# Split weights: the lower halves by TensorE and ScalarE instead of GpSimd

### Which function is being tuned?

```python
D = _pairwise_euclidean(small, large)
...
    r = d_ij + jnp.minimum(jnp.minimum(up, left), diag)
...
i_idx, j_idx, valid = _backtrack(R, T_small, T_large)
...
x = x + _L0_xattn_ref(ctx_1024, _layernorm(x))
x = x + _L0_attn_ref(_layernorm(x), W_in, ...)
x = x + _L0_ffn_ref(_layernorm(x), ...)
```

### What does the change do?

GpSimd builds a second constant, minus the identity, and no longer subtracts. For each piece TensorE adds two f32 products into one of two PSUM banks, identity times raw and minus identity times the upper half, and ScalarE copies the bank into the lower half before it stores it. A new semaphore tells ScalarE that a bank is complete; TensorE waits for the copy of two pieces earlier before it writes the bank again. TensorE's wait for all upper halves becomes one wait per piece.

```diff
@@
         ident = sb("ident", [P, P])
+        nident = sb("nident", [P, P])
@@
+            def piece_bank(i):
+
+                if i == IN_PIECES:
+                    return bank[6 + i % 2][:, 0:KC * REST].rearrange("p (c n) -> p c n", c=KC)
+                return bank[6 + i % 2][:, :]
@@ gpsimd
+                    ch.link(pool.memset(nident[:, :], 0.0))
+                    ch.link(pool.affine_select(out=nident[:, :], in_=nident[:, :], compare_op=ALU.not_equal,
+                                               fill=-1.0, base=0, pattern=[[-1, P]], channel_multiplier=1))
@@
-                    for i in range(PIECES):
-                        raw_piece, upper, lower = piece_views(i)
-                        pool.wait_ge(w_upper, i + 1)
-                        if i >= 2:
-
-                            pool.wait_ge(half_out[i % 2], 16 * total(stores, i - 2, 2))
-                        pool.tensor_tensor(lower, raw_piece, upper.bitcast(F32), ALU.subtract).then_inc(w_lower, 1)
@@ scalar
+                    def lower_piece(i):
+                        raw_piece, upper, lower = piece_views(i)
+                        act.wait_ge(w_diff, i + 1)
+                        if i >= 2:
+                            act.wait_ge(half_out[i % 2], 16 * total(stores, i - 2, 2))
+                        act.activation(lower, piece_bank(i), ACT.Copy).then_inc(w_lower, 1)
@@
                         if i:
+                            lower_piece(i - 1)
                             store_piece(i - 1)
@@ tensor
-                    pe.wait_ge(w_upper, PIECES)
+                    pe.wait_ge(s_const, 1)
+                    for i in range(PIECES):
+                        raw_piece, upper, _ = piece_views(i)
+                        pe.wait_ge(w_upper, i + 1)
+                        if i >= 2:
+                            pe.wait_ge(w_lower, i - 1)
+                        pe.matmul(piece_bank(i), lhsT=ident[:, :], rhs=raw_piece, start=True, stop=False)
+                        pe.matmul(piece_bank(i), lhsT=nident[:, :], rhs=upper.bitcast(F32), start=False,
+                                  stop=True).then_inc(w_diff, 1)
                     pe.wait_ge(dve_done, path_near)
                     keep_warm(pe, 24)
```

More of the change, by code:

```diff
@@ L163, in perceiver @@
         w_lower = sem("w_lower")
+        w_diff = sem("w_diff")
         dist_in = [sem(f"dist_in{q}") for q in range(4)]
```

### What did one profiled run look like?

One profiled execution on the slowest core, in us unless ns is written; L12 is line 12 of the kernel. 1 busy time (PEld: TensorE's weight loads), 2 busy tenths in 40 slices (PEclk: granted clock), 3 DMA queues, 4 the chain that ended last, 5 costly groups with the idle time before them and its releaser, 6 DMA issues.

```text
span 968.6 us, 16698 instructions
## 1 busy us (share of the span) xinstructions
PE 734.4 (76%) x5582; PEld 589.0 (61%) x5582; DVE 727.8 (75%) x1692; ACT 350.1 (36%) x634; POOL 473.7 (49%) x395
## 2 busy tenths in 40 slices
PE   4990000000799999997999989889998987999897
PEld 3770000000577887786888768668886776888676
DVE  5555999999669887739888755898884669888634
ACT  3662111000044444334444414444441354444223
POOL 3003324000027998215799812459993135999513
PEclk9996555555989999879999988999998799999989
DMA  5549857100621111014111201321110011111002
GB/s 182 182 146 226 222 128 244 55 14 0 230 75 45 45 44 67 1 34 151 45 45 45 67 3 34 120 66 45 45 59 22 23 44 55 45 45 67 1 23 66
DMA packets 79459, 73.92 MB, mean 76 GB/s; under 512 B 23177, under 2 KB 62098, under 8 KB 79250
## 3 DMA queue, kind: packets, MB, share of 16 engines
q1 hardware_dynamic: 62018, 57.21, 19.7%
q10 hardware_dynamic: 17360, 15.63, 5.2%
HBM read 58.48 MB, written 13.11 MB: 74 GB/s over the span
## 4 chain that ended last, share of the span: by engine, by line
PE 54%; issue 8%; DVE 8%; POOL 2%; DMA 1%; ACT 1%; SPq 0%; DVEq 0%; POOLq 0%; ACTq 0%
PE bank L941 12%; PE bank L889 8%; PE bank L890 8%; PE bank L891 8%; PE bank L995 4%; PE bank L967 3%; PE bank L980 2%; DVE d_acc L1366 2%; PE bank L204 2%; PE bank L1073 1%; DVE X L1472 1%; PE bank L914 1%; PE bank L1078 1%; PE bank L1075 1%; PE bank L1074 1%
## 5 line engine op out<-in xcount | busy, mean ns | idle before, releaser
L1366 DVE SCALAR_TENSOR_TENSOR d_acc<-bank,cw,d_acc 128x504 f32<-128x504 f32 (+2 forms) x192 | 140.9, 734 | 57.8 <-ACT d_acc L1135 53.1
L204 PE MATMUL bank<-w_in,later 128*128 128x512 f32 x178 | 49.0, 420 | 167.1 <-DVE junk L581 167.1
L204 PEld LDWEIGHTS bank<-w_in,later 128*128 128x128 f32 x178 | 34.7, 200 | 176.9 <-issue 169.3
L1254 POOL TENSOR_TENSOR d_hh_low<-d_th,d_hh_up 128x256 fp32r<-128x256 f32 x72 | 52.0, 744 | 182.8 <-ACT d_th L1190 182.8
L1207 POOL TENSOR_TENSOR d_steps<-d_da_s,tri 128x1024 fp32r<-128x1024 f32 x64 | 126.3, 1976 | 29.1 <-DVE d_da_s L1338 29.1
L941 PE MATMUL bank<-w_out,d_yg 128*128 128x256 f32 x512 | 131.7, 403 | 2.3 <-POOL d_yg L1227 2.3
L889 PE MATMUL bank<-d_XT,w_in 128*128 128x512 f32 x264 | 119.2, 451 | 11.4 <-DVE d_acc L1366 11.2
L1218 POOL TENSOR_TENSOR d_M<-d_decay,d_G 128x512 f32<-128x512 f32 x64 | 97.0, 1516 | 33.9 <-DVE d_G L1411 18.7
L941 PEld LDWEIGHTS bank<-w_out,d_yg 128*128 128x128 f32 x512 | 95.6, 196 | 20.4 <-POOL d_yg L1227 3.5
L890 PE MATMUL bank<-d_XT_low,w_in 128*128 128x512 f32 x264 | 107.9, 409 | 0.0
L891 PE MATMUL bank<-d_XT,d_w_tile 128*128 128x512 f32 x256 | 103.0, 402 | 0.0
(11 more groups left out here) (209 smaller groups left out, 1687.0 us busy)
## 6 DMA issues: line engine op xcount, KB each, us to landing
cr<-in_ctx_dram SPq DMA_DIRECT2D x32, 512.0 KB, 4.7
d_w_tile<-w_low SPq DMA_DIRECT2D x64, 256.0 KB, 2.6
d_e_tile<-e_lower SPq DMA_DIRECT2D x36, 256.0 KB, 2.6
cr<-in_L_attn_W_in_dram ACTq DMA_DIRECT2D x16, 256.0 KB, 5.6
w_low<-cr ACTq DMA_DIRECT2D x16, 256.0 KB, 5.1
e_upper<-cr ACTq DMA_DIRECT2D x9, 256.0 KB, 2.1
e_lower<-cr ACTq DMA_DIRECT2D x9, 256.0 KB, 2.6
w_e<-e_upper SPq DMA_DIRECT2D x1, 2304.0 KB, 12.0
```

Of the source, the lines that this page charges most:

```text
L204: pe.matmul(p_y1[:, :], lhsT=later[:, :], rhs=w_in[:, 0, 0:512], start=True, stop=True)
L1366: ins = v.scalar_tensor_tensor(a, p_x[:, :].rearrange(AL, t=T)[:, :, 0:T - back], cw[:, c, k:k + 1], a, ALU.mult, ALU.add)
```

### How fast was the old version?

| | before |
|---|---|
| time, median of three (lowest to highest) | 969.42 us (966.76 to 970.11) |
| the profiled execution: its span in the trace (no separate time was taken of it) | 968.6 us |
| TensorE busy | 734.4 us, 76% |
| VectorE busy | 727.8 us, 75% |
| ScalarE busy | 350.1 us, 36% |
| GpSimd busy | 473.7 us, 49% |

### What was predicted before the run?

The prediction took VectorE's dependent chain to bound the first stage and so the program's end. Removing 24 x 1.0 = about 24 us of holds, with the added work hidden, gave 945 us, range 941.5 to 949.5.

### Faster or slower?

Faster: a run takes 2.4% less time than it did.

The changed kernel takes 943.2 us (median of four runs, 940.95 to 944.15) where the kernel before takes 968.09 us (four runs, 965.07 to 970.11). The medians are 24.9 us apart. The ratio on record is 0.9756, with a 95% interval from 0.9725 to 0.9788, which is 20.5 to 26.6 us less.

What follows compares the result with a forecast made beforehand.

Steps and rivals of the forecast that it cites:

- VectorE's dependent chain: Between 84 us and about 249 us VectorE's row recursion, choices and backward path set the pace, while TensorE stands idle for 167.11 us.
- 24 x 1.0 = 24 us: On VectorE's path, 24 of GpSimd's 26 subtractions each hold up one instruction by 1.0 to 1.07 us; the change removes this.
- engines with slack: In the first stage, the added TensorE products and ScalarE's extra copy fit into waiting time and do not hold VectorE up.
- the split end near 190 us: On TensorE, the split into upper and lower halves starts at 78 us and ends near 190 us.
- the 24 products before the second stage: TensorE's keep-warm products before the second stage would begin at about 217 us instead of 241.56 us.
- 26 pairs of products of 4.3 us at half clock: In the split on TensorE, each piece's pair of f32 products takes 4.3 us at half the clock, 26 pieces 112 us.
- The rival in which the pairs come in series with the old pace: In the split, 26 x 8.5 = 221 us would end it at 300 us, kernel about 1,028 us; chance of slower 0.04.

### Why was the prediction right?

**What bounds the kernel.** The prediction said that in the first stage VectorE's dependent chain (the cost table, the choices, the backward path) sets when the second stage begins. That held: the chain became 24.03 us shorter in the traces (163.70 to 139.67 us), the second stage began 24.8 us earlier (250.25 to 225.45 us), and the span fell by 26.2 us.

**The main cause.** GpSimd's 24 subtractions that fell on this chain each held one VectorE instruction up by about 1.0 us: 24 x 1.0 = 24 us were forecast, 24.03 us were measured in the chain. Compared one by one, exactly 24 of the chain's 562 instructions were longer before, each beside a subtraction of its own, by 1.00 us on average (0.58 us for the piece of 320 columns, 0.88 to 1.09 us for the others). The 76 row scans kept their median (346 ns before, 345 ns after), and only their maximum fell, from 1387 to 352 ns. The cause was shown by putting it back: with the subtractions put back on GpSimd beside all the new work, the kernel took 970.4 us against 969.91 us for the kernel before (ratio 0.999 to 1.0027), and the long instructions were back, with a longest scan of 1359 ns. With the subtractions taken out and nothing put in their place, the chain was 139.6 us long, where the changed kernel's is 139.67 us.

**Why about 1.0 us for a subtraction of 1.28 us.** The hold lasts to the end of GpSimd's instruction, so what counts is what is left of it when the next VectorE instruction wants to read; that instruction then runs to its end a little after. The 24 ends before the change show it: however long the hold, the held row scans ended 0.147 to 0.150 us after their subtraction, the held copies 0.022 to 0.030 us after theirs. Each subtraction split into two halves gave 48 holds of 0.46 us on average and almost the same total (967.24 us, ratio 0.9979 to the kernel before; chain 161.9 us). A fixed price per instruction would have given about 992 us (an estimate: 24 us more than before).

**What of the subtraction does it.** The prediction left this open. With GpSimd writing zeros for about as long, and reading nothing, the kernel took 952.4 us. No scan was held (longest 352 ns), but 12 one-input copies of four columns were, up to 1018 ns from 163, and they hold 6.3 of the 6.4 us by which that chain stayed longer than the changed kernel's. So two-input instructions of VectorE were held beside GpSimd's subtractions alone, copies also beside instructions that only write. That the subtraction's reads are what holds the two-input ones is inferred from this contrast. The Trainium skill, "SBUF — State Buffer", section "SBUF: two separate sides", calls this an exclusive lock on a shared pair of ports, held for the whole instruction, and not a shared bandwidth. The traces agree: in one case, with the subtractions put back, the subtraction ran from 102.01 to 103.35 us, and a scan that usually takes 0.69 us and that began at 102.15 us ended at 103.91 us.

**What the change adds.** The prediction put it on engines with slack and had the split end near 190 us and the 24 products before the second stage begin at about 217 us. Measured: the last copy at 182.83 us with its stores landed before 186.81 us, and the products at 216.68 us. The end of the split near 190 us was met by luck. It was forecast as 26 pairs of products of 4.3 us at half clock, 112 us of TensorE's time from 78 us on. Measured from one pair's start to the next's, the first pair took 3.54 us (78.03 to 81.57), and where the products were shorter a pair took 1.88 us from its start to its end (84.35 to 86.23); all 26 kept TensorE busy for 66.9 us, at a mean granted clock of 0.78 between 78 and 184 us. What stretched the split to 183 us was left out of that forecast: TensorE waited for ScalarE's rounded pieces, and ScalarE, which waited 6.7 us for products, waited about 43 us for stores and loads. The 112 us did not enter the sum that gave the time. The rival in which the pairs come in series with the old pace, and the split outlasts the path (1,028 us), did not come near (its pace of 4.2 us was read from the first 16 of the 26 subtractions; all 26 began within 91.4 us, 3.7 us apart on average): 33.88 us of waiting were left on TensorE. The changed kernel measured beside the kernel without any subtractions gave 946.79 against 948.76 us, and their chains 139.7 and 139.6 us, so the added work shows no cost.

**What did not matter.** With TensorE at work through the first stage the mean granted clock over the span was 0.903, where it was 0.868 before. With the same work and the subtractions put back it was 0.901, and no time was gained; without the subtractions and without that work it was 0.874, and the gain was there. So the clock is not the cause.

### What carries over to other kernels?

When VectorE's chain sets the end, compare the median and the maximum of one of its repeated instructions: a few that are about 1 us longer than the median, each ending just after an instruction of GpSimd, suggest that an engine "off the path" is on it, and a run without those GpSimd instructions shows whether it is. Here each of them cost about its own time less what was already over (1.0 of 1.28 us). Cutting them into halves hardly helped (967.24 us against 969.91); moving the work to engines that wait did (TensorE and ScalarE, with 33.88 us to spare). GpSimd instructions that only write were cheaper: they held no two-input instruction, but they did hold copies.

### What did the runs show that was not expected?

Memsets on GpSimd held up VectorE's copies of only 32 x 4 elements: the longest took 1018 ns against 163, beside a memset of 1024 columns that takes 956 ns. Of the 108 copies (two sets of three after each block of four rows but the last) 12 were held, which was worth 6.3 us in this chain, a quarter of the whole gain.

Subtractions got longer too. In the kernel before, the longest took 1625 ns where the median was 1277; it began 0.13 us into a 260-column scan of VectorE that took 0.70 us. This fits a wait of GpSimd for VectorE, but no run tested it. The scan held beside this subtraction lost 0.97 us, no more than others did.
